# A macaron block on eight cores: transposes by transfer become TensorE transposes, and the order of bias sums and token work changes

## The edit

The transfers that transposed P, the outputs and LN2's tokens are gone. TensorE transposes them against an identity into PSUM; P and the outputs use banks of the ring (kinds "T" and "A"), read through a bf16 view `psB` that overlies the same banks. ScalarE copies up to 1024 columns of a turned step to PT, VectorE the rest. In the FFN's token stage POOL normalises (before: ScalarE), ScalarE evacuates both halves of the turned tokens, the dispatch evacuations are divided anew, and the choice of tokens and the dispatch masks come first in VectorE's order. In attention the queries' bias sums of a head stand one by one between M's evacuations, and the sums of the keys after them.

```diff
@@ the order in which uses of the six banks follow each other @@
+    for h in range(H):
+        for ib in range(8):
+            add("M", 8 * h + ib, 2)
+            if h > 0 and ib < 2:
+                add("T", 16 * h - 2 + ib, halves_of(16 * h - 2 + ib))
+            if h > 0 and h % 2 == 0 and ib == 5:
+                add("A", h // 2 - 1, 2)
+        add("Q", h, 32)
+        if h % 2 == 0:
+            add("V", h // 2, 16)
+        for p in range(16):
+            k = 16 * h + p
+            add("S", k, banks_of(ORDER[p]))
+            if p >= 2:
+                add("T", k - 2, halves_of(k - 2))
...
@@ SyncE @@
-            for k in range(NSTEP):
...
-                e.dma_start_transpose(
-                    PT_sb[k % 4][:, 0: 128 * n].rearrange("p (i q) -> p i q", i=n),
-                    P_sb[k % 4][:, 0: 128 * n].rearrange("p (i k) -> p i k", i=n)
-                ).then_inc(s_pt[k % 4], 16)
...
@@ GpSimd @@
+            def norm(n):
+                u = xa_use(f, 0, n)
+                e.wait_ge(v_nmi, 16 * f + n + 1)
...
+                e.tensor_scalar(slot(u), slot(u), stat[:, 16 + n % 4: 17 + n % 4],
+                                stat[:, 20 + n % 4: 21 + n % 4],
+                                op0=ALU.mult, op1=ALU.add).then_inc(g_ap, 1)
...
-            for h in range(H):
+            for h in range(1, H):
+                head_weights(e, h)
+                e.wait_ge(v_nat, nn)
+                e.dma_start(bq_row[:], bkqv[h, 1024:2048].partition_broadcast(128)
+                            ).then_inc(s_bq, 16)
+                natural(0, h)
...
@@ TensorE @@
+            def turn(k):
+
+                n = ORDER[k % 16] + 1
+                e.wait_ge(a_ex, PIECES[k + 1])
+                for j in range(halves_of(k)):
+                    b = take(FIRST["T", k] + j)
+                    for i2 in range(8 * j, min(n, 8 * j + 8)):
+                        o = 1024 * b + 128 * (i2 - 8 * j)
+                        i = e.transpose(psB[:, o: o + 128],
+                                        P_sb[k % 4][:, 128 * i2: 128 * (i2 + 1)], ident[:])
+                    i.then_inc(p_tp, 1)
...
+                    if p >= 2:
+                        turn(k - 2)
                     if p >= 3:
...
                         values(k - 3)
...
@@ VectorE @@
+        DI_V = [[1, 3, 5], [2, 5]]
...
+                    query_bias(h, [ib])
+                if h == 0:
+                    key_bias(0)
...
+                if h + 1 < H:
+                    key_bias(h + 1)
...
+                    if p >= 2:
+                        turned(k - 2)
                     if p >= 3:
                         output(k - 3)
...
@@ ScalarE @@
-                    normed(e, slot(u), slot(u), n + 1).then_inc(a_ap, 1)
...
+            def turned(k):
+
+                n = min(8, ORDER[k % 16] + 1)
+                e.wait_ge(p_tp, TURNED[k] + 1)
...
+                e.activation(PT_sb[k % 4][:, 0: 128 * n], psB[:, 1024 * b: 1024 * b + 128 * n],
+                             AF.Copy).then_inc(a_tp, 1)
...
+                    if p >= 2:
+                        turned(k - 2)
                     e.wait_ge(v_nm, k + 1)
```

More of the change, by code:

```diff
@@ L40, in banks_of, with halves_of, ring_uses, add @@
     return (qb + 4) // 4
[L43 to L48, removed]
-    for h in range(H):
[L50 to L55, removed]
-        for p in range(16):
[L57 to L67, removed]
+def halves_of(k):
+    return 1 if ORDER[k % 16] < 8 else 2
+def ring_uses():
+    uses, first = [], {}
+    def add(kind, i, n):
+        first[kind, i] = len(uses)
+        uses.extend((kind, i, j) for j in range(n))
+    for h in range(H):
+        for ib in range(8):
[7 more added lines that the diff above has]
+            add("V", h // 2, 16)
+        for p in range(16):
+            k = 16 * h + p
+            add("S", k, banks_of(ORDER[p]))
+            if p >= 2:
+                add("T", k - 2, halves_of(k - 2))
+    add("T", NSTEP - 2, halves_of(NSTEP - 2))
+    add("T", NSTEP - 1, halves_of(NSTEP - 1))
+    add("A", H // 2 - 1, 2)
+    return uses, first
+USES, FIRST = ring_uses()
+SCORES, PIECES, TURNED, TURNED_V = [0], [0], [0], [0]
+for _k in range(NSTEP):
+    _nb = banks_of(ORDER[_k % 16])
+    SCORES.append(SCORES[-1] + _nb)
+    PIECES.append(PIECES[-1] + len(runs(FIRST["S", _k], _nb, 2)))
+    TURNED.append(TURNED[-1] + halves_of(_k))
+    TURNED_V.append(TURNED_V[-1] + halves_of(_k) - 1)
 def xa_use(f, late, n):
@@ L317, in di_banks @@
             return [0, 1, 2, 3] if f == 0 else [2, 3, 7]
+        DI_V = [[1, 3, 5], [2, 5]]
+        DI_A = [[c for c in range(8) if c not in v] for v in DI_V]
         def di_evacuated(f, r):
-            n, c = 16 * f + r // 8, r % 8
-            return (v_di if c % 2 else a_di), 4 * n + c // 2 + 1
+            n, c = r // 8, r % 8
+            mine, sm = (DI_V, v_di) if c in DI_V[f] else (DI_A, a_di)
+            before = 16 * len(mine[0]) if f == 1 else 0
+            return sm, before + len(mine[f]) * n + mine[f].index(c) + 1
         def f2_evacuated(f, r):
@@ L381, in sync_program @@
             e.wait_ge(p_cb, 32)
-            for i in range(2):
-                e.wait_ge(s_ln[i], 16 * 8)
+            e.wait_ge(p_lt, 16)
             e.dma_start(bv_row[:], bv_r[0, :].partition_broadcast(128)).then_inc(s_row, 16)
@@ L696, in ffn_pe, with turn_normed @@
             e.wait_ge(v_sel, 16 * (f + 1))
+            def turn_normed(n):
+                e.wait_ge(a_ap2, n + 1)
+                if n >= 2:
+                    e.wait_ge(a_lt, n - 1)
+                for c in range(8):
+                    i = e.transpose(psT[:, 1024 * (n % 2) + 128 * c: 1024 * (n % 2) + 128 * (c + 1)],
+                                    lnb[:, 1024 * (n % 2) + 128 * c: 1024 * (n % 2) + 128 * (c + 1)],
+                                    ident[:])
+                i.then_inc(p_lt, 1)
             for n in range(16):
@@ L705, in ffn_pe @@
                     i.then_inc(p_cb, 1)
-        def ring_release(n):
[L709 to L719, removed]
+                if f == 0 and n >= 2:
+                    turn_normed(n - 2)
+            if f == 0:
+                turn_normed(14)
+                turn_normed(15)
+        def ring_release(n):
+            kind, i, j = USES[n]
+            if kind == "M":
+                return v_m, 2 * i + j + 1
+            if kind == "Q":
+                return a_q, 32 * i + j + 1
+            if kind == "V":
+                return v_v, 16 * i + j + 1
+            if kind == "A":
+                return a_sa, 2 * i + j + 1
+            if kind == "T":
+                return (a_tp, i + 1) if j == 0 else (v_tp, TURNED_V[i + 1])
+            r = runs(FIRST["S", i], banks_of(ORDER[i % 16]), 2)
+            piece = max(x for x in range(len(r)) if r[x][0] <= j)
+            return a_ex, PIECES[i] + piece + 1
         def attn_pe(e):
@@ L740, in values, with turn_outputs @@
                 i.then_inc(p_av, 1)
+            def turn(k):
[8 more added lines that the diff above has]
+                    i.then_inc(p_tp, 1)
+            def turn_outputs(g):
+                e.wait_ge(v_o, 32 * (g + 1))
+                for j in range(2):
+                    b = take(FIRST["A", g] + j)
+                    for q in range(8):
+                        i = e.transpose(psB[:, 1024 * b + 128 * q: 1024 * b + 128 * (q + 1)],
+                                        stg[:, 128 * (8 * j + q): 128 * (8 * j + q + 1)], ident[:])
+                    i.then_inc(p_sa, 1)
             e.wait_ge(v_cb, 32)
+            e.wait_ge(a_lt, 16)
             e.wait_ge(v_c, 1)
@@ L753, in attn_pe @@
                     for jh in range(2):
-                        b = take(RM[h] + 2 * ib + jh)
+                        b = take(FIRST["M", 8 * h + ib] + jh)
                         for c in range(8):
@@ L760, in attn_pe @@
                         i.then_inc(p_m, 1)
+                    if h > 0 and ib < 2:
+                        turn(16 * h - 2 + ib)
                     if h > 0 and 1 <= ib <= 3:
                         values(16 * h - 4 + ib)
-                if h == 0:
-                    for i in range(2):
-                        e.wait_ge(s_ln[i], 16 * 8)
+                    if h > 0 and h % 2 == 0 and ib == 5:
+                        turn_outputs(h // 2 - 1)
                 for ts in range(4):
@@ L781, in attn_pe @@
                     for tb in range(16):
-                        b = take(RV[h] + tb)
+                        b = take(FIRST["V", h // 2] + tb)
                         for c in range(8):
@@ L797, in attn_pe @@
                         kw = min(512, 128 * (qb + 1) - 512 * i2)
-                        b = take(RS[k] + i2)
+                        b = take(FIRST["S", k] + i2)
                         for c in range(8):
@@ L808, in attn_pe @@
                         values(k - 3)
-            for k in range(NSTEP - 3, NSTEP):
-                values(k)
+            turn(NSTEP - 2)
+            values(NSTEP - 3)
```

(91 more changed lines are left out.)

135 lines of the change are left out of this document (67 added, 68 removed).

## The program it belongs to

```python
# x: (8, 2048, 1024); 16 heads; each head has full 1024-wide keys and queries, 64-wide values
x = x + 0.5 * ffn(layernorm(x))
x = x + attn(layernorm(x))
x = x + 0.5 * ffn(layernorm(x))

def attn(x):
    y = einsum('bnd,hde->bhne', x, Wkqv) + bkqv        # k (1024), q (1024), v (64)
    A = einsum('bhnd,bhmd->bhnm', q, k) / sqrt(1024)   # causal mask, softmax over m
    sa = einsum('bhnm,bhmd->bnhd', softmax(A), v).reshape(B, N, 1024)
    return sa @ Wp + bp

def ffn(x):                                            # groups of 32 tokens, 128 experts of width 32
    logits = einsum('bgtd,des->bgtes', grouped, controller) + tie
    perm = (logits == max(logits, axis=t))             # each expert picks one token of a group
    inner = relu(einsum('bgesd,desf->bgesf', dispatched, f1) + bias)
    return einsum('bgesd,bgtes->bgtd', einsum('bgesf,esfd->bgesd', inner, f2), perm)
```

## Baseline

| what | value |
| --- | --- |
| time, median of 3 runs | 3397.87 us (3394.16 to 3750.59) |
| profiled execution, its own time | 3397.32 us |
| its span, slowest core | 3395.0 us |
| PE busy | 2950.8 us (87%) |
| DVE, ACT, POOL busy | 1615.4, 991.8, 322.4 us |
| chain that ended last | PE 74%, DMA 10%, DVE 8%, issue 5%, ACT 3% |
| PE busy in 600 to 2900 us | 2239.43 us, granted clock 1.00 |
| PE busy in 60 to 180 us (tokens of the first FFN) | 81.93 us, granted clock 0.80 |
| PE busy in 360 to 480 us | 21.89 us |

### One profiled run, no edit

The page is one execution under the profiler, slowest core; times in us unless marked ns, Lnnn a source line. Parts: engine busy times, 40 slices in busy tenths (PEclk is TensorE's granted clock), DMA queues, the critical chain, the costliest instruction groups (busy, mean ns, idle before and its releaser), DMA issues.

```text
span 3395.0 us, 52658 instructions; the slowest of 8 cores (3367.1 to 3395.0 us)
## 1 busy us (share of the span) xinstructions
PE 2950.8 (87%) x18256; PEld 1472.7 (43%) x18256; DVE 1615.4 (48%) x3891; ACT 991.8 (29%) x1905; POOL 322.4 (9%) x463
## 2 busy tenths in 40 slices
PE   5676129999999999999999999999999999956777
PEld 2243014444544454444444444544544454423243
DVE  5656243535454453545354544535453432435555
ACT  3443102232323232232322232222323232313342
POOL 1112321010000101010100101010101000000111
PEclk9798559999999999999999999999999999977799
DMA  3195887283748556463846476464737431252197
GB/s 97 44 149 138 177 128 118 52 130 58 122 66 116 94 92 98 81 114 54 134 70 109 67 116 96 83 107 71 120 55 127 80 55 20 50 146 75 44 150 223
DMA packets 445807, 333.16 MB, mean 98 GB/s; under 512 B 337136, under 2 KB 356208, under 8 KB 445552
## 3 DMA queue, kind: packets, MB, share of 16 engines
q0 software_dynamic: 109968, 205.55, 37.1%
q1 hardware_dynamic: 335584, 124.27, 17.6%
HBM read 396.85 MB, written 25.17 MB: 124 GB/s over the span
## 4 chain that ended last, share of the span: by engine, by line
PE 74%; DMA 10%; DVE 8%; issue 5%; ACT 3%; POOL 0%; DVEq 0%; SPq 0%; ACTq 0%; POOLq 0%
PE psF L773 26%; PE psF L800 20%; PE psF L756 13%; DMA PT_sb<-P_sb 3%; PE psF L678 3%; DMA xa<-x 2%; PE psF L616 2%; ACT P_sb L1186 2%; PE psF L564 2%; PE psF L784 2%; PE psO L592 2%; PE psO L736 1%; DVE mxv L1057 1%; PE psF L647 1%; DMA nat<-wkqv 1%
## 5 line engine op out<-in xcount | busy, mean ns | idle before, releaser
L800 PE MATMUL psF<-ln_fm,Q_sb 128*128 128x512 bf16 (+3 forms) x5120 | 978.6, 348 | 42.2 <-ACT P_sb L1186 42.2
L773 PE MATMUL psF<-ln_fm,M_sb 128*128 128x512 bf16 x4096 | 886.7, 379 | 0.0
L800 PEld LDWEIGHTS psF<-ln_fm,Q_sb 128*128 128x128 bf16 x5120 | 468.3, 98 | 501.0 <-issue 63.6
L1170 ACT ACTIVATE Q_sb<-psF,u_sb 128x512 bf16<-128x512 f32 x512 | 351.8, 687 | 1015.7 <-PE psF L773 1015.7
L773 PEld LDWEIGHTS psF<-ln_fm,M_sb 128*128 128x128 bf16 x4096 | 400.8, 98 | 483.3
L1186 ACT ACTIVATE P_sb<-psF,nmx 128x1024 bf16<-128x1024 f32 (+7 forms) x416 | 336.8, 815 | 825.5 <-DVE nmx L1072 824.8
L756 PE MATMUL psF<-wk_sb,wq_sb 128*128 128x512 bf16 x2048 | 456.6, 382 | 40.6 <-DVE M_sb L1024 40.0
L1057 DVE TENSOR_REDUCE mxv<-psF 128x1 f32<-128x512 f32 (+2 forms) x224 | 236.6, 1068 | 300.0 <-PE psF L800 299.7
L756 PEld LDWEIGHTS psF<-wk_sb,wq_sb 128*128 128x128 bf16 x2048 | 197.3, 98 | 271.5 <-issue 46.9
L509 POOL DMA_DIRECT2D nat<-wkqv x256 | 136.1, 542 | 1872.2 <-DVE nat L984 1870.5
L1024 DVE CAST M_sb<-psF 128x512 bf16<-128x512 f32 x256 | 176.4, 691 | 211.4 <-PE psF L756 211.4
(11 more groups left out here) (81 smaller groups left out, 1792.8 us busy)
## 6 DMA issues: line engine op xcount, KB each, us to landing
nat<-wkqv POOLq DMA_DIRECT2D x256, 256.0 KB, 7.7
wq_sb<-wqT POOLq DMA_DIRECT2D x16, 2048.0 KB, 20.7
wk_sb<-wkT POOLq DMA_DIRECT2D x16, 2048.0 KB, 32.5
f2s<-f POOLq DMA_DIRECT2D x16, 1024.0 KB, 10.6
xs<-xa SPq DMA_DIRECT2D x32, 512.0 KB, 4.2
xa<-x SPq DMA_DIRECT2D x16, 512.0 KB, 3.7
f1s<-f POOLq DMA_DIRECT2D x16, 512.0 KB, 13.3
xlb<-f POOLq DMA_DIRECT2D x16, 512.0 KB, 11.8
```

The source lines that it names most:

```text
L773: i = e.matmul(bank(b), M_sb[:, 1024 * c + 128 * jb: 1024 * c + 128 * (jb + 1)], ln2_fm[:, 2048 * c + 512 * ts: 2048 * c + 512 * (ts + 1)] ...
L800: i = e.matmul(bank(b, kw), Q_sb[:, 2048 * c + 128 * qb: 2048 * c + 128 * (qb + 1)], ln2_fm[:, 2048 * c + 512 * i2: 2048 * c + 512 * i2 + kw],
L1170: e.activation(Q_sb[:, 2048 * jb + 512 * ts: 2048 * jb + 512 * (ts + 1)], bank((RQ[h] + n) % 6), AF.Identity, bias=u_sb[:, 8 * (h % 2) + j ...
```

## Expected

TensorE was taken to bound attention; 3398 + 130 (transposes) + 100 (ring waits) - 18 (queue transposes) - 38 (head 0) - 50 (token stages) - 10 (LN2, last FFN) = 3512 us. Predicted 3510 us, range 3410 to 3610.

## Timing with the edit

The edit cost 7.3% of the run time.

The changed kernel takes 1.0728 times the time of before, 95% interval 1.0655 to 1.0801. On the median of before in that comparison, 3396.0 us, that is about +247 us. The profiled execution of the change took 3641.8 us with a span of 3640.3 us on its slowest core. (Runs in which one die had a lower granted clock are left out of the ratio, which is why it is not the quotient of the plain medians, 3704.2 and 3396.0 us.)

The account below looks back on a forecast made before the run.

Parts of the forecast that it names:

- TensorE bounds attention: Attention, 600 to 2900 us: TensorE busy 2239 of 2300 us at full clock, so added transposes go straight onto the path.
- the transposes' own work: TensorE in attention: 2176 P transposes and 128 of outputs, at least 54 ns each, +125 to 140 us, say +130.
- the waits for banks: Ring of six in attention: a pair of score steps uses eight banks, not five; 130 to 160 us replace 42.2, +100.
- waits for the queue's transposes: Attention: what the queue transposes cost TensorE is small, 17.7 us, and goes away, -18.
- head 0's wait for the bias sums: Head 0: TensorE's 40.0 us wait while VectorE summed 24 blocks ahead of M's first evacuation goes, -38.
- token stages, LN2, last FFN: Outside attention: token stages give back perhaps 50 us, LN2's way to attention and the turn to the last FFN about 10.
- four waits of 2 to 2.5 us in a head: First half of each of 16 heads: small step waits for the large step's first bank, some four times, 130 to 160 us.
- The chain from a step's last matmul to its first exponential: Behind a large score step: taken as 3.3 us when DVE runs ahead, with transposes covering about 1 us.
- the FFN's token stages: Two stages with TensorE idle 45.2 and 40.0 us: earlier mask and POOL's normalisation give back perhaps 50; higher clock may help.
- LN2's way to attention: Between first FFN and attention: together with the turn to the last FFN, a gain of about 10 us.

## Afterwards

### Why the prediction missed

The kernel was forecast to become 114 us slower (3398 to 3512 us) because TensorE bounds attention; it became about 247 us slower. The direction held, and both losses that were named, the transposes' own work and the waits for banks, are there. The step that failed is the price of those waits. They were put at +100 us net and measured +183; and the slower matmuls behind them, through the lower clock, were put at nothing and cost another +55.

**Main cause.** The score steps, and now the turned (transposed) blocks of P too, take their banks of PSUM in turn from a ring of six. With the turned blocks a pair of score steps (one of one bank, one of four) uses eight banks instead of five, and the small step behind a large one must wait for the large step's first exponential. With P's transposes back on the transfer queue, and with only their places kept in the ring, with no transposes and no copies, attention took 371 us more than without the places (kernel 1.080 times before, against 0.967): 262 us are longer waits for exponentials, 98 us slower score matmuls. With the transposes made as well it was 1.078, the changed kernel 1.073. So P's transposes on TensorE cost some 358 us of kernel time, for which the places in the ring are enough by themselves, and all other parts of the change gave 111 us back.

**How the sum compares.** The traces of before and after give, of 245 us of span:

| term | forecast | measured | from |
| --- | --- | --- | --- |
| transposes' own time on TensorE | +130 | +114 | P's 2176, in a kernel with unread transposes and no ring places |
| waits for exponentials | +100 | +183 | 42.2 to 225.4 us |
| slower scores behind the waits | 0 | +55 | scores busy 978.6 to 1033.8 us |
| waits for the queue's transposes | -18 | -37 | 39.6 to about 2 us |
| head 0's wait for the bias sums | -38 | -40 | 40.0 to 0 us |
| token stages, LN2, last FFN | -60 | -44 | -21 and -23 us of the two stretches outside attention |
| sum | +114 | +231 | 14 us are not taken apart; the outputs' 128 transposes, 9.3 us busy, are among them |

The term for the queue's transposes was low because it was read up to 2960 us: the longest of these waits, 21.9 us, stands at the end of attention, behind the last transfer of P.

**The waits.** The forecast was four waits of 2 to 2.5 us in a head. The trace of the changed kernel has seven, and one more at the next head's M (the product of queries' and keys' weights): in the head that begins its score steps near 2464 us 2.6, 2.5, 2.9 and 2.9 us in the half with steps of one and four banks, but also 0.75, 0.6 and 0.75 us in the half with two and three, and 1.1 at M, 14 us in all. The chain from a step's last matmul to its first exponential was taken rightly at 3.3 us; the forecast stopped following the ring at the fourth pair. How the loss grows with the number of banks shows that the distance in the ring is what counts: with 5, 7 and 8 banks a pair and P's transposes on the queue, the waits were 47.5, 187 and 309 us and the profiled executions took 3286, 3469 and 3657 us.

**The clock.** This term was missing. In the kernel before no wait of the scores for an exponential was longer than 1.5 us, and after one of 1.32 us the granted clock was 1.00. In the changed kernel a wait of 2.63 us, ahead of which TensorE was busy without a gap from 2454 to 2461 us at a clock of 1.00, is itself followed by 3 us at a granted clock of 0.53, all but a little of it at the lower of the two levels (1.2 of 2.4 GHz), in which matmuls of 512 columns start every 427 ns instead of 216 (886.7 us busy for 4096 in M's product with the tokens). The transposes as such do not slow the scores: with unread transposes made on TensorE and no places taken, the scores were busy for 980.4 us, against 978.6 before. The Trainium skill, in TensorE: Matmul & The Clock Gate, section "Wait — 56ns, not 53.3ns?", states a start-to-start of 426.7 ns cold and 215.7 ns warm for 512 columns; this trace agrees with both. The same page, section "A second HAM failure mode: psum-queue depth-cycling", describes throughput lost between bursts when a kernel cycles through banks of PSUM and TensorE idles shortly in between; the runs bear it out. When unread transposes were put into the four long waits of each head, 2080 more on TensorE in all, the waits fell from 234 to 122 us, none of the scores' over 2.0 us, the scores' mean fell from 360 to 346 ns, the granted clock from 600 us to the end of the last scores rose from 0.98 to 1.00, and the kernel became some 55 us faster (1.0776 to 1.0615 times before).

**The transposes' work.** It was forecast as going straight onto TensorE's path, +130 us. The size was about right, 114 us, but it is not a term that stands by itself. Made alone, with no places in the ring, it cost 86 us net, as it covered 28 us of other waits. On top of the ring's places it cost about nothing, because TensorE made the transposes while it would have waited: waits 309 to 234 us, scores 1073 to 1037 us.

**The gains.** Head 0's wait of 40.0 us for the bias sums went as forecast. For the FFN's token stages the forecast took 45.2 and 40.0 us of idle time, behind the dispatch masks, and 50 us of gain; the first is the idle time ahead of the dispatch matmuls of both FFNs, the second that ahead of attention's projection, in the second token stage. The first did not fall: it became 45.4 us, most of it behind ScalarE's evacuations (37.4 us), which now carry more of the work. Ahead of the projection TensorE idles 15.6 us for the residual sum where it had 31.6 us behind the masks, and 11.8 us for the projection's weights where it had 5.1 us for the outputs' transfer. The dispatch matmuls' busy time fell from 91.7 to 79.1 us, and the granted clock of the two stretches outside attention rose from 0.80 to 0.83 and from 0.86 to 0.89. The largest single gain of the first stretch stands at its end, on LN2's way to attention, for which the forecast had allowed, together with the turn to the last FFN, about 10 us. It is the wait ahead of the first product with the bias rows, before and after (total us, times, the longest).

```profile
PE psO L746 <- DVE bqT_sb L975: 49.2, 1, 49.2
...
PE psO L809 <- DVE bqT_sb L1040: 17.3, 1, 17.3
```

In part it only moved: TensorE now also waits for the normalised stream that it turns, and in the first stretch the 59.7 us of waits for the combined stream became 72.5 us. Together that is 108.9 us before and 89.8 us after; the loads of the bias rows stand behind LN2's tokens in SyncE's order in both kernels. With P's transposes back on the queue, all other parts together made the kernel 0.967 times before, 111 us faster; the two stretches outside attention were 18 and 36 us shorter and attention 57 us.

**What was ruled out, and what is open.** The copies out of PSUM are not the cause, though ScalarE is busy 214 us with them and they stand before the exponentials in its order: a kernel with places and transposes but no copies took 1.0776 times before, inside the changed kernel's interval of 1.0655 to 1.0801. It has one wait of 21.2 us for the transfer queue that the changed kernel lacks; taken off, the two spans differ by under 4 us. What makes the clock fall behind one wait and not behind another of the same length is open. Which part of the gain in the stretches outside attention is due to POOL's normalisation and which to VectorE's new order was not tried, nor was another order of the ring's uses with the transposes on TensorE.

### What to carry to other kernels

When work moves onto an engine through a shared ring of buffers, count the ring first: how many buffers one period uses before and after, and what must have ended before the first of the next period may be written. Follow that over the whole period, not only its worst part. Here work placed where the engine would wait was nearly free, while places in the ring cost 371 us with nothing done in them. And when waits of two to three us appear on TensorE, add what the matmuls behind them lose to the lower clock: here 55 us on top of 183.

### What the runs showed of the hardware

- In the changed kernel four waits of 2.1 to 3.3 us stood in each head, with some 8 to 11 us of work on TensorE between them, and behind some of them the granted clock fell to its lower level (0.53 over the 3 us behind one of them). The length of the wait alone did not decide it. The block of 32 matmuls behind the first of these waits took 6.64 us in eight heads and 8.2 to 8.33 us in the other eight, and waits of 2.20 and of 2.63 us stand before both kinds. Behind the shorter waits, of 1.1 us or less, the score blocks took the same time in every head (8 matmuls of 512 columns 1.89 us). In the kernel with filled waits, none of the scores' over 2.0 us, the scores' mean was that of a kernel without the long waits (346 and 347 ns).
- Transposes put into the waits kept the clock up: with them the granted clock of attention rose from 0.98 to 1.00, and the matmuls behind them ran at full clock. The Trainium skill, in TensorE: Matmul & The Clock Gate, section "Part 4: PE-mode transpose", states that the full clock does not engage for transposes; here the first stretch below, of transposes and four small matmuls, was granted 1.00, and so was the one behind it (granted clock after the busy times), so for a clock that is already up the measurement decides against it.

```profile
1935.00:1937.00 2.00, 2.00 (x39) 1.90 (x35) 1.20 (x5) 0.56 (x1) 0.00 (x0) 1.00 0.00 0
1937.80:1940.80 3.00, 2.95 (x32) 2.07 (x34) 1.16 (x5) 0.84 (x2) 0.00 (x0) 1.00 0.67 49
```

- A transpose of 128x128 in bf16 cost TensorE 53 ns net among other matmuls, though its group shows 163.4 / 2176 = 75 ns busy. Groups overlap: in the changed kernel 16 transposes that start at 2472.19 us last 1.06 us, and the next group starts 0.90 us after them.
- One normalisation of 128x1024 in f32 took POOL 1195 ns where ScalarE had taken 1227 ns, so the move cost no latency there:

```profile
L450 POOL TENSOR_SCALAR xa<-xa,stat 128x1024 f32<-128x1024 f32 x9 | 10.8, 1195 | 33.6 <-DVE stat L909 33.6
```
